# The first layer's router on rows before their normalization, and two subtractions cut in pieces

## The edit

The first layer's logits are computed from the transposed sum `h1T` that is there already, with a matrix whose columns have their mean taken away (`centered`), so that the mean of the row drops out; the spread is a positive factor that keeps the order of the logits, and is multiplied in only for the two chosen ones (`scaled`), ahead of ScalarE's exponential. The transposes of the normalized rows on TensorE (`r1`) and their copy on ScalarE (`r1_x2T`) are gone for this layer. The logits go to another pair of PSUM banks and are copied out ahead of `r1_apply`. In the last group the choice is made ahead of the normalization. TensorE has three tiles of the embedding ahead of `b1` in place of two. The VectorE remainder of 3072 columns is made by three instructions, GpSimd's of 2048 by four.

```diff
@@ TensorE
             def r2(l, g, h, j):
                 s = S[l.name]
-                pe.wait_ge(s.x2T_ready, g + 1)
+                if l is L1:
+                    pe.wait_ge(s.x2T_ready, g + 1)
+                else:
+                    pe.wait_ge(h1T_ready, g + 1)
+                    pe.wait_ge(consts_dve, 2)
                 for t in range(TILES):
-                    mm = pe.matmul(pair[2][0:l.rows, t * l.E:(t + 1) * l.E], x2T[l.name][:, t, :], selT[l.name][:, :],
-                                   start=True, stop=True)
+                    of_tile = x2T[:, t, :] if l is L1 else h1T[:, t * ROWS:(t + 1) * ROWS]
+                    mm = pe.matmul(logits[l.name][:, t * l.E:(t + 1) * l.E], of_tile,
+                                   selT["L1"] if l is L1 else centered[:, :], start=True, stop=True)
                 mm.then_inc(s.lg_ps, 1)
...
-                tiles(0, 2)
+                tiles(0, 3)
                 b1(g, h, j)
                 if ahead_a:
                     a1(g + 1, o, jo)
...
-                tiles(2, 4)
+                tiles(3, 5)
                 b2(g, h, j)
-                tiles(4, 9)
+                r2(L0, g, h, j)
+                tiles(5, 9)
...
                 if ahead_a:
                     a3(g + 1, o, jo)
-                r1(L0, g, h, j)
-                if ahead_a:
                     a4(g + 1, o, jo)
-                r2(L0, g, h, j)
                 tiles(11, KT)
@@ ScalarE
-                    act.activation(w.eg[:, :, :], w.top8[:, :, 0:TOP], ACT.Exp, scale=-1.0).then_inc(s.eg_ready, 1)
+                    act.activation(w.eg[:, :, :], w.eg[:, :, :], ACT.Exp, scale=-1.0).then_inc(s.eg_ready, 1)
...
-                r1_x2T(L0, g, h, j)
                 r1_rows1(L0, g, h, j)
@@ VectorE
-                dve.tensor_tensor(x_lo[:, :, :].rearrange("p k n -> p (k n)"), x,
-                                  x_hi[:, :, :].rearrange("p k n -> p (k n)").bitcast(F32), ALU.subtract)
+                for k in range(0, KC, 2):
+                    dve.tensor_tensor(x_lo[:, k:k + 2, :].rearrange("p k n -> p (k n)"),
+                                      x[:, k:k + 2, :].rearrange("p k n -> p (k n)"),
+                                      x_hi[:, k:k + 2, :].rearrange("p k n -> p (k n)").bitcast(F32), ALU.subtract)
...
+            def scaled(g):
+                w = W["L0"]
+                dve.tensor_tensor(w.eg[:, :, :], w.top8[:, :, 0:TOP], LNB.rs[:, :, None].to_broadcast([ROWS, TILES, TOP]),
+                                  ALU.mult).then_inc(S["L0"].top_ready, 1)
...
                 r1(L0, g, h, j)
-                if ahead_a:
-                    a1_apply(g + 1, o, jo)
+                if not ahead_a:
+                    r2(L0, g, h, j)
+                    st = r2_top(L0, g, h, j)
+                    r1_apply(L0, g, h, j)
+                    scaled(g)
+                    r3(L0, g, h, j, st)
+                    r3_slots(L0, g, h, j, st)
+                    r2_gate(L0, g, h, j, st)
+                    return
+                a1_apply(g + 1, o, jo)
+                r2(L0, g, h, j)
                 r1_apply(L0, g, h, j)
                 if ahead_e:
                     low(g + 2, h, j + 1)
...
-                if ahead_a:
-                    a2(g + 1, o, jo)
-                    a3(g + 1, o, jo)
-                st = r2(L0, g, h, j)
+                a2(g + 1, o, jo)
+                a3(g + 1, o, jo)
+                st = r2_top(L0, g, h, j)
+                scaled(g)
                 r2_gate(L0, g, h, j, st)
-                if ahead_a:
-                    a4(g + 1, o, jo)
+                a4(g + 1, o, jo)
                 r3(L0, g, h, j, st)
...
+            dve.wait_ge(sel_ps, 1)
+            dve.scalar_tensor_tensor(centered[:, :], sel_sums, -1.0 / D, selT["L0"], ALU.mult, ALU.add).then_inc(consts_dve, 1)
@@ GpSimd
-                pool.tensor_tensor(x_lo0[:, :, :].rearrange("p k n -> p (k n)"),
-                                  xin[h][0][:, 0:KS, :].rearrange("p k n -> p (k n)"),
-                                  x_hi0[:, :, :].rearrange("p k n -> p (k n)").bitcast(F32), ALU.subtract)\
-                    .then_inc(split0, 1)
+                for k in range(KS):
+                    ins = pool.tensor_tensor(x_lo0[:, k, :], xin[h][0][:, k, :], x_hi0[:, k, :].bitcast(F32),
+                                             ALU.subtract)
+                ins.then_inc(split0, 1)
```

More of the change, by code:

```diff
@@ L226, in __init__ @@
         self.rows1_ready = sem(f"{n}_rows1_ready")
-        self.x2T_ps = sem(f"{n}_x2T_ps")
-        self.x2T_ready = sem(f"{n}_x2T_ready")
+        if n == "L1":
+            self.x2T_ps = sem(f"{n}_x2T_ps")
+            self.x2T_ready = sem(f"{n}_x2T_ready")
+        else:
+            self.lg_read = sem(f"{n}_lg_read")
         self.lg_ps = sem(f"{n}_lg_ps")
@@ L296, in build @@
         pair = [ps[:, 2 + 2 * n:4 + 2 * n, :].rearrange("p b n -> p (b n)") for n in range(3)]
+        routed = {l.name: pair[2][0:l.rows, 0:TILES * l.E] for l in (L0, L1)}
+        logits = {"L0": pair[1][0:L0.rows, 0:TILES * L0.E], "L1": routed["L1"]}
+        sel_sums = pair[2][:, 2 * BANK - L0.E:]
         ident = sb("ident", [128, 128])
@@ L308, in build @@
         selT = {"L0": small[:, 3 * D + SEQ:][:, 0:L0.E], "L1": small[:, 3 * D + SEQ + L0.E:][:, 0:L1.E]}
+        centered = sb("centered", [D, L0.E])
         cols = small[:, SMALL - 8:SMALL - 4]
@@ L355, in build @@
         rows = [r[0:ROWS] for r in rows_all]
-        x2T = {"L0": toks[1][:, :, :].rearrange("p t d -> p (t d)")[:, 0:GT].rearrange("p (t n) -> p t n", t=TILES),
-               "L1": XT[:, 0:TILES * WIDE].rearrange("p (t n) -> p t n", t=TILES)}
+        x2T = XT[:, 0:TILES * WIDE].rearrange("p (t n) -> p t n", t=TILES)
         slots = [sb(f"slots{h}", [128, TILES, TOP], U32) for h in range(3)]
@@ L461, in build @@
         x_hi0_ready, split0 = sem("x_hi0_ready"), sem("split0")
+        sel_ps = sem("sel_ps")
         consts_in = sem("consts_in")
@@ L784, in a3 @@
                 pe.wait_ge(s_read, g)
+                pe.wait_ge(S["L0"].lg_read, g)
                 for n in range(2):
@@ L806, in b1 @@
                 pe.wait_ge(S["L0"].rank_read, g)
+                pe.wait_ge(S["L0"].htok_ready, g)
                 for i in range(GI):
@@ L818, in r1 @@
                 pe.wait_ge(s.rows0_ready, g + 1)
-                if l is L1:
-                    pe.wait_ge(s.rank_read, g)
+                pe.wait_ge(s.rank_read, g)
                 T_from_tok(lambda t: rows_of(l, g, h)[:, t, 0, 0:D], 2, l.rows).then_inc(s.x2T_ps, 1)
@@ L835, in r3 @@
                 pe.wait_ge(s.oh_ready, g + 1)
-                out_ = pair[2][0:p, 0:TILES * l.E].rearrange("p (t e) -> p t e", t=TILES)
+                out_ = routed[l.name].rearrange("p (t e) -> p t e", t=TILES)
+                if l is L0:
+                    pe.wait_ge(s.htok_ready, g + 1)
                 pe.matmul(out_, before16[0:p, 0:p], w.ohs[:, :, 0:l.E], start=True, stop=False,
@@ L850, in tables @@
                 pe.wait_ge(s.slot_ready, l.groups)
+                pe.wait_ge(s.htok_ready, l.groups)
                 table, column = snap[l.name], ones16[0:l.rows, 0:1]
@@ L1020, in _ @@
             pe.wait_ge(consts_dve, 1)
+            pe.matmul(sel_sums, ones[:, :], selT["L0"], start=True, stop=True).then_inc(sel_ps, 1)
             for f, first in ((a1, 0), (a2, 6), (a3, 10), (a4, 13)):
@@ L1204, in r1_x2T @@
                 act.wait_ge(s.x2T_ps, g + 1)
-                copy(x2T[l.name][:, :, :],
+                copy(x2T[:, :, :],
                      pair[2][:, 0:TILES * 128].rearrange("p (t r) -> p t r", t=TILES)[:, :, 0:l.rows])\
@@ L1388, in mid_step @@
                     powers(one_of(g + 3), one_of(g + 2), g + 4)
-            act.wait_ge(consts_dve, 2)
+            act.wait_ge(consts_dve, 3)
             act.preload_act_table_set("natural_log_exp_and_others")
@@ L1434, in low @@
                 dve.wait_ge(x_hi_ready, g)
-                x = xin[h][SPLIT][:, :, :].rearrange("p k n -> p (k n)")
+                x = xin[h][SPLIT]
                 if g == 1:
@@ L1491, in newton @@
                 dve.wait_ge(step, st.all())
-            NA, NBB, NR = 6, 1, {"L0": 11, "L1": 14}
+            NA, NBB = 6, 1
+            routing_steps = {l.name: Steps(0) for l in (L0, L1)}
             def e0(g, h, j):
@@ L1560, in r1_apply @@
                 ln = second[l.name]
-                newton(ln, Steps(NR[l.name] * g), s.dveR, s.guessB, g + 1)
+                newton(ln, routing_steps[l.name], s.dveR, s.guessB, g + 1)
                 if l is L0:
@@ L1576, in r2 @@
                 s = S[l.name]
-                st = Steps(NR[l.name] * g + 3)
+                st = routing_steps[l.name]
                 E, w, p = l.E, W[l.name], l.rows
                 dve.wait_ge(s.lg_ps, g + 1)
-                logit = pair[2][0:p, 0:TILES * E].rearrange("p (t e) -> p t e", t=TILES)
+                logit = logits[l.name].rearrange("p (t e) -> p t e", t=TILES)
```

(23 more changed lines are left out.)

## The computation

```python
def _layernorm(x, axis=-1, eps=1e-05):
    m = jnp.mean(x, axis=axis, keepdims=True)
    v = jnp.var(x, axis=axis, keepdims=True)
    return (x - m) / jnp.sqrt(v + eps)
...
    def _L0_ffn_ref(x, expert_sel, keys, values):
        xt = x.reshape(-1, d)
        sel = jax.nn.sigmoid(xt @ expert_sel.T)
        sel_val, sel_idx = jax.lax.top_k(sel, TOP_K)
        w = jnp.zeros((T, E), dtype=xt.dtype).at[jnp.arange(T)[:, None], sel_idx].add(sel_val)
        h = jax.nn.relu(jnp.einsum('td,edh->teh', xt, keys))
        out = jnp.einsum('teh,te,ehv->tv', h, w, values)
        return out.reshape(B, S, -1)
...
    h = _L0_tok_ref(x, L0_tok_W, L0_tok_b, L0_tok_class_token, L0_tok_pos_embed)
    h = h + _L0_attn_ref(_layernorm(h, axis=-1), L0_attn_Wk, L0_attn_bk, L0_attn_Wq, L0_attn_bq, L0_attn_Wv, L0_attn_bv)
    h = h + _L0_ffn_ref(_layernorm(h, axis=-1), L0_ffn_expert_sel, L0_ffn_keys, L0_ffn_values)
    h = h + _L1_attn_ref(_layernorm(h, axis=-1), L1_attn_k)
    h = h + _L1_ffn_ref(_layernorm(h, axis=-1), L1_ffn_router_w, ...)
```

## Where the time went without the edit

| | before |
|---|---|
| median of 3 runs | 1129.82 us (1129.4 to 1130.45) |
| the profiled execution | 1132.7 us, its span 1131.0 us |
| TensorE busy | 923.8 us (82%) |
| VectorE busy | 863.0 us (76%) |
| GpSimd busy | 673.6 us (60%) |
| ScalarE busy | 501.6 us (44%) |

### One profiled run, no edit

How to read it: one execution, slowest core, us unless ns; L and a number is a source line. 1 busy time by engine, 2 the same in 40 slices (tenths; PEclk the granted TensorE clock), 3 DMA queues, 4 the chain that set the end, 5 groups by cost and what they waited for, 6 DMA issues and landing times.

```text
span 1131.0 us, 21764 instructions
## 1 busy us (share of the span) xinstructions
PE 923.8 (82%) x6072; PEld 777.9 (69%) x6072; DVE 863.0 (76%) x3342; ACT 501.6 (44%) x1341; POOL 673.6 (60%) x622
## 2 busy tenths in 40 slices
PE   6999999999999975466576874766638999999992
PEld 2576667776776654366565774766638999999992
DVE  0488988889888984566676896899765777888883
ACT  1345555554455432111112543666524555665651
POOL 1026667776666744466777667777774555555552
PEclk9999999999999986588997887777758999999997
DMA  9855665566655023377789954565356888889886
GB/s 373 323 212 202 225 216 193 195 221 224 227 207 197 24 58 106 103 207 202 212 230 300 301 195 163 175 207 192 94 193 231 267 275 287 263 271 332 299 293 227
DMA packets 118666, 246.59 MB, mean 218 GB/s; under 512 B 20914, under 2 KB 85936, under 8 KB 112400
## 3 DMA queue, kind: packets, MB, share of 16 engines
q1 hardware_dynamic: 78016, 191.53, 50.4%
q0 software_dynamic: 18592, 34.68, 9.1%
q10 hardware_dynamic: 21936, 18.98, 5.5%
HBM read 201.68 MB, written 45.43 MB: 218 GB/s over the span
## 4 chain that ended last, share of the span: by engine, by line
PE 40%; DVE 24%; DMA 10%; issue 10%; SPq 7%; ACT 4%; POOL 3%; ACTq 1%; DVEq 0%; POOLq 0%
PE ps L961 9%; PE ps L939 6%; PE ps L742 4%; DMA xin<-lists_L 3%; PE ps L809 3%; POOL lists_L L2083 3%; PE ps L793 3%; DMA results_L<-xin 2%; SPq L604 2%; SPq L602 2%; SPq L595 2%; PE ps L735 2%; PE ps L781 2%; PE ps L766 2%; DVE idx L1604 2%
## 5 line engine op out<-in xcount | busy, mean ns | idle before, releaser
L2083 POOL DMA_INDIRECT lists_L<-rows,slots x250 | 281.5, 1126 | 175.9 <-issue 173.5
L2111 POOL DMA_INDIRECT results_L<-xin x145 | 144.0, 993 | 119.3 <-DVE xin L1878 89.4
L2111 POOL DMA_INDIRECT results_L<-xin,place x146 | 143.7, 984 | 64.2 <-issue 38.9
L742 PE MATMUL ps<-xin,w_emb 128*128 128x512 f32 x292 | 138.5, 611 | 11.3 <-DMA w_emb<-in_w_main 8.6
L961 PE MATMUL ps<-xin,QK 128*128 128x128 f32 x838 | 116.1, 290 | 1.4 <-DVE xin L1878 1.4
L961 PEld LDWEIGHTS ps<-xin,QK 128*128 128x128 f32 x838 | 108.7, 206 | 2.7 <-issue 2.6
L918 PE MATMUL ps<-ident,xin 128*128 128x128 f32 x291 | 65.9, 309 | 45.6 <-DMA xin<-lists_L 43.4
L1283 ACT ACTIVATE QK<-ps,xin 128x256 f32<-128x256 f32 x164 | 64.2, 474 | 81.4 <-PE ps L939 81.4
L2092 POOL TENSOR_TENSOR x_lo<-xin,x_hi 128x2048 fp32r<-128x2048 f32 x13 | 60.1, 4626 | 65.6 <-ACT x_hi L1130 65.3
L742 PEld LDWEIGHTS ps<-xin,w_emb 128*128 128x128 f32 x292 | 53.1, 195 | 60.8 <-issue 48.6
L1852 DVE TENSOR_SCALAR xin<-xin 128x128 f32<-128x128 f32 x291 | 92.7, 364 | 0.6
(11 more groups left out here) (313 smaller groups left out, 2437.1 us busy)
## 6 DMA issues: line engine op xcount, KB each, us to landing
xin<-in_x_main SPq DMA_DIRECT2D x48, 1536.0 KB, 6.7
xin<-in_w_L SPq DMA_DIRECT2D x81, 578.0 KB
xin<-in_w_L SPq DMA_DIRECT2D x98, 128.0 KB
xin<-lists_L SPq DMA_DIRECT2D x64, 132.0 KB
xin<-in_w_L ACTq DMA_DIRECT2D x65, 128.0 KB
xin<-in_difference SPq DMA_DIRECT2D x13, 640.0 KB, 4.9
xin<-in_distance SPq DMA_DIRECT2D x13, 640.0 KB
x_hi<-results_L SPq DMA_DIRECT2D x11, 640.0 KB, 5.4
```

The lines of the kernel that those rows point to most:

```text
L742: mm = pe.matmul(psE[h], w_emb[:, k, :], xin[h][c][:, n, :], start=(k == 0), stop=False, skip_group_check=True)
L2083: pool.indirect_dma_start(out=lists[l.name], out_offset=bass.IndirectOffsetOnAxis(ap=slots_of(l, g, h)[:, t, k:k + 1], axis=0), in_=buf[:, ...
L2111: pool.indirect_dma_start(out=results[l.name], out_offset=bass.IndirectOffsetOnAxis(ap=where, axis=0), in_=yblk[u][:, q, :], in_offset=Non ...
```

## Timing with the edit

New time over old: 1.0098, so slower.

| | before | after |
|---|---|---|
| median of 10 runs | 1131.18 us | 1141.15 us |
| ratio | | 1.0098, 95% interval 1.0070 to 1.0125 |
| span of the profiled execution | 1131.0 us | 1141.4 us |
| last entries of the first layer's table (end of the front) | 466.18 us | 478.34 us |
| from there to the end | 664.8 us | 663.1 us |

The kernel became slower by about 10 us, and all of it lies in the front. GpSimd's subtractions mark the steps of the front. The first of the 13 starts at 72.7 us before and 70.7 after, the last at 378.1 before and 393.9 after. So the part ahead of the first one was 2.0 us shorter, the 12 steps between cost 17.8, and the part after the last subtraction became 3.7 us shorter, 84.4 for 88.1.

A forecast was written before the change was run, and what follows sets the result against it. The prediction took TensorE's own work as the limit in the front's steady steps. It summed 8.5 us from 13 steps and 4.5 us from the last two groups to 13 us saved: 1117 us, between 1109 and 1126.

The forecast's parts named there:

- The smaller pieces let `oh` in after at most one of them, which frees 1.2 us: Steady step: VectorE's comparison would wait at most one piece, a quarter of GpSimd's 4.66 us, freeing about 1.2 us on VectorE.
- TensorE is busy 49.05 of 50 us, so its own work sets the pace: Steady part of the front: TensorE, busy 49.05 of 50 us at full clock, sets the pace and stays the limit.
- VectorE spends 0.6 us of its gain again on scaling and gate: Steady step: `scaled` and waiting for ScalarE's 0.20 us exponential take back some 0.6 of about 1.2 us freed on VectorE.
- Five transposes fewer are worth 0.65 us in a step: Steady steps, TensorE: 0.45 us from transposes, up to 0.3 from idle times; about 0.65 in each of 13, 8.5 us.
- The last two groups give 4.5 us: End of the front: most of 3.8 us goes in the last group, about 1 us in the one before; 4.5 us.
- The rival: Steady loop: no handover between pieces, later gate adds 0.6 us in 13 steps, 8 against 4.5; 1133 us; slower: chance 0.06.

## Looking back

### Why the prediction was wrong

**The main cause of the 10 us.** GpSimd and VectorE, not TensorE, set the step, through a chain that closes on itself: GpSimd's subtraction; VectorE's comparison `oh`, which marks the experts chosen for each row and ends only when that subtraction has; ranks and slots; ten sends, one of which ends only when VectorE's own long subtraction has; then the next subtraction. The change lengthened this chain at four places, from 25.32 to 26.67 us in a typical step of 12: 0.37 us in the subtraction, as four instructions take 5.00 us and one takes 4.63; 0.46 from its end to the first send, as VectorE now scales two values and waits for ScalarE's exponential there; 0.10 in the first send; and 0.42 in the send beside VectorE's subtraction, which ends later. The first and some 0.15 of the last are the pieces', the rest is the router part's (the change without the pieces). The 12 steps cost 17.8 us in all, 3.2 of them in one step at TensorE's lower clock, and the end of the front gave 3.7 back; another 2.0 us at the start are for the most part TensorE's clock there. Each part alone made the kernel slower: the router part to 1.0044 and the pieces to 1.0069 of the time before. With the pieces alone TensorE had its full clock from 100 to 350 us, and the step was still 0.53 us longer. With three quarters of GpSimd's subtraction left out, and the wait for it gone, the same router part made the kernel faster by 13.3 us, 1113.3 for 1126.6.

**"The smaller pieces let `oh` in after at most one of them, which frees 1.2 us": failed.** `oh` was issued 1.62 us into the four pieces, took 3.81 us and ended with the last one; with the pieces alone it took 3.00 us. The prediction took it for granted that two engines that hold each other up change over at the end of an instruction. The Trainium skill, in "SBUF — State Buffer", section "SBUF: two separate sides", says that VectorE and GpSimd share a pair of ports as an exclusive lock, for which a VectorE instruction with two SBUF inputs contends with a GpSimd one that reads SBUF, and that the one that starts first has it for the whole instruction while the other fully blocks. The trace agrees for whole instructions: before the change `oh` waited 2.0 us and ended 0.42 us after the subtraction of 4.66 us. At the borders between instructions that follow each other without a gap, the waiting engine was as a rule not let in: in 22 of the 26 steps of two kernels, the changed one and the one with the pieces alone, both instructions of `oh` waited for the last piece. In the other four the first of the two went in at the last border, and the second waited all the same.

**"TensorE is busy 49.05 of 50 us, so its own work sets the pace": failed, and this was the step that turned the sign.** A busy share of 98% said that TensorE had at most half a microsecond to spare in a step; it did not say that it came last. With three quarters of GpSimd's subtraction left out, the kernel before became faster by 0.4%, its steps 24.9 us instead of 25.45, with all of TensorE's work in place. So TensorE was the next limit, 0.4 to 0.5 us behind: 3.3 us off the subtraction gave no more than that. The row that told it was there, the last send ahead of the subtraction that starts at 250.22:

```profile
249.20 0.99 POOL L2083 DMA_INDIRECT lists_L<-rows,slots  x1 [0.30 <-issue]
```

It ends at 250.19, the subtraction starts right behind it, and `oh` ended right behind the subtraction, at 255.30. The two together make a chain without slack, and what is added to it costs in full.

**"VectorE spends 0.6 us of its gain again on scaling and gate": nearly the size, the wrong place.** It measured 0.46 us, and it was set against a gain that did not come. With the gate taken after the ranks, the kernel with the router part took 1131.4 us for 1137.0.

**"Five transposes fewer are worth 0.65 us in a step": hidden, and too large.** Where the chain through the subtraction had slack, the steps fell from 24.9 to 24.5 us. In the changed kernel this time came back as idle time ahead of the rank matmuls, 1.8 to 2.1 us in 8 of the 13 steps and 0.4 to 0.8 in the others. After some of the long ones the clock fell from 2.4 GHz to its lower level, 1.2 GHz; after one, it was there from 238 to 245 us, and VectorE's second statistics came 31.2 us after those of the step before instead of 26.7.

**"The last two groups give 4.5 us": right in kind, near in size.** The part after the last subtraction was 3.7 us shorter in the full change, 4.6 with the router part alone, and 7.0 with the subtraction short.

**The rival was named with its mechanism, but priced too low.** Pieces that do not hand over, a later gate and a gain only at the end were said to give 1133 us. The measured 1141 has 1.35 us more in a step where 0.6 was written: the price of the pieces themselves and the later end of VectorE's subtraction were left out.

### What to carry to other kernels

Before a busy share names the limit, look for engines that start an instruction with no gap after the last one and close a loop over a step; time from one start to the next on each of them, and price every new wait by whether it lies in such a loop. The missing gap alone does not prove it: in the kernel before with the short subtraction GpSimd still had none ahead of its subtraction, but VectorE's comparison was issued 1.6 us after the subtraction's end, so the loop had slack. Cutting a long instruction so that another engine may get in has to be seen on the chip: here it let in one of two comparisons in 4 of 26 steps and no send, and the pieces cost 0.1 us each. Compare the stretch ahead of the change too: the start was 2.0 us faster, and most of that was TensorE's clock. A change that shortens an engine which is not in the loop, however busy, gives only idle time until the loop is shortened first; the same router change that cost 0.44% gave 1.2% once the wait for the subtraction was gone.

### What the runs showed of the hardware

- Instructions of GpSimd that follow each other without a gap mostly kept VectorE's comparison of two SBUF operands out past their borders, 3.81 us beside four pieces of about 1.25 us. In 4 of 26 steps one comparison was let in at the last border, 0.58 to 0.96 us after its issue, and GpSimd's last piece then took 1.36 to 1.38 us. What decides it stays open. VectorE's three pieces of about 1.2 us held an indirect send of GpSimd past their borders in all 11 steps of the changed kernel in which the two met, 3.80 us for 0.99.
- VectorE's other work ran beside GpSimd's subtraction without delay: maxima and their indices, and the cast ahead of `oh`, which took 0.17 us in the middle of it.
- GpSimd's subtraction of 2048 columns took 4.63 us in one instruction and 5.00 to 5.16 in four.
- In the steps of the changed kernel TensorE's clock fell after idle times of 2.01, 2.03, 1.79 and 1.80 us ahead of the rank matmuls, and stayed up after others of 1.77, 2.03, 1.77 and 2.06 us. Their length alone does not tell which; what does stays open.
